# Expert tiles chosen by routing, in place of a dense expert pass, for 7 of 8 token chunks of a graph-attention and mixture-of-experts layer

### What is the reference?

```python
def reference(x, adj, Wq, Wk, Wg, bg, bias, W1, b1, W2, b2):     # x [4096,128], adj [4096,4096] int32
    f = layernorm(x)                                             # graph attention on the normalised rows
    att = softmax(where(adj > 0, cosnorm(f @ Wk.T) @ cosnorm(f @ Wq.T).T, -9e15), axis=1)
    has = (adj.sum(1) > 0)[:, None]
    x = x + 0.5 * where(has, att @ f, f) + 0.5 * f
    t = layernorm(x)                                             # 8 experts, each token to its best 2
    vals, ids = top_k(t @ Wg + bg + bias, 2)
    combine = (one_hot(ids, 8) * softmax(vals)[..., None]).sum(1)
    h = relu(einsum('td,edh->teh', t, W1) + b1)                  # hidden 256 for each expert
    return x + einsum('ted,te->td', einsum('teh,ehd->ted', h, W2) + b2, combine)
```

### What was edited?

Tokens of chunks 0 to 6 go only to their two experts. Chunks are taken in groups (0,1), (2,3), (4,5), (6). For each group TensorE and VectorE compute each token's slot in a list sorted by expert and padded to 128 for each expert (`count`, `route`), for the largest possible number of tiles: 23, 23, 23 and 15, in all 84. GpSimd writes the tokens' rows (a float16 and a bfloat16 half, 512 bytes) to these slots in DRAM with indirect DMAs, and SP reads them back transposed, four tiles at a time. TensorE and ScalarE load the expert's number of each tile into a register (`value_load`) and take the weights by it. Tile outputs go to DRAM, and indirect DMAs gather each token's two rows, which VectorE weights and adds (`mix`). SP first fills the 84 x 128 DRAM rows with zeros. `tiles(n)` are the tiles of step n: 64 lie in steps below 128 (one in a step, two in a step of chunk 7), and 20 in steps 128 to 147. Chunk 7 stays dense, after them.

```diff
+    GROUPS = ((0, 1), (2, 3), (4, 5), (6,))
+    NT = [SUB * len(g) for g in GROUPS]
+    TILES = [2 * n + E_N - 1 for n in NT]
...
         @block.sync
         def _(sp):
...
-            sp.wait_ge(wff_in, 32)
-            for q in range(NQ):
-                if q >= 2:
-                    sp.wait_ge(conv, QS * (q - 1))
-                load_adj(0, q)
...
+                sp.dma_start_transpose(out=xs[:, j % PT, :, 0:n * P],
+                                       in_=xs_d[g][k * P:(k + n) * P, :]).then_inc(xs_in[j % PT], 16)
...
+            sp.wait_ge(wff_in, 32)
+            load_adj(0)
+            load_adj(1)
+            sp.wait_ge(k2_set, 4)
+            for g in range(len(GROUPS)):
+                sp.dma_start(xs_d[g].rearrange("(t p) d -> p t d", p=P),
+                             xs[:, 0, 0:1, 0:2 * D].broadcast_to([P, TILES[g], 2 * D])).then_inc(cleared, 16)
+            for n in range(-4, STEPS + 2):
+                k = n // QS + 2
+                if n % QS == 0 and 2 <= k < C * NQ:
+                    sp.wait_ge(conv, QS * (k - 1))
+                    load_adj(k)
+                for m in tiles(n + 3):
+                    if m == 0 or PIECE_OF[m] != PIECE_OF[m - 1]:
+                        load_rows(PIECE_OF[m])
+                for j in piece_ends(n - 2):
+                    store_y(j)
...
         @block.gpsimd
...
             turns(pool, 0, turn)
...
+            for m, v in ((before, 1.0), (every, 1.0), (below, 1.0), (xs[:, 0, 0, 0:2 * D], 0.0)):
+                nc.gpsimd.memset(m if m.shape[-1] == 2 * D else m[:], v).then_inc(k2_set, 1)
...
+            def scatter(g):
+
+                pool.wait_ge(x2r_ok, GROUPS[g][-1] + 1)
+                pool.wait_ge(idx_ok, g + 1)
+                pool.wait_ge(cleared, 16 * len(GROUPS))
+                for i in range(NT[g]):
+                    for k in range(2):
+                        t = FIRST_NT[g] + i
+                        nc.gpsimd.indirect_dma_start(
+                            out=xs_d[g], out_offset=bass.IndirectOffsetOnAxis(ap=idx[:, k, t:t + 1], axis=0),
+                            in_=x2r[:, i // SUB, i % SUB, :], in_offset=None).then_inc(rows_out, 16)
...
         @block.scalar
...
-            def hidden(m, p, u):
...
+            def hidden(m, z):
+
+
+                e = act.value_load(owner[0:1, m:m + 1], min_val=0, max_val=E_N - 1)
                 act.wait_ge(z_ps, m + 1)
-                A.activation(h_f[:, u], ps_z[:], ACT.Relu, scale=1.0 / W_SCALE, bias=b1c[:, bass.ds(p, 1)]).then_inc(h_ok, 1)
-                act.wait_ge(h_ok, m + 1)
-                A.activation(h_h[:, u], h_f[:, u], ACT.Copy).then_inc(hh_ok, 1)
+                if m >= 2:
+                    act.wait_ge(hl_ok, m - 1)
+                for f in range(FB):
+                    mm = A.activation(h_f[:, m % 2, f * P:(f + 1) * P], z[:, f * P:(f + 1) * P], ACT.Relu,
+                                      scale=1.0 / W_SCALE, bias=b1c[:, bass.ds(e * FB + f, 1)])
+                mm.then_inc(h_ok, 1)
...
         @block.tensor
...
+            def hidden(m, z):
+
+
+                j, k = PIECE_OF[m], m - PIECE_OF.index(PIECE_OF[m])
+                if m in FIRST_TILE:
+                    pe.wait_ge(idx_ok, FIRST_TILE.index(m) + 1)
+                e = pe.value_load(owner[0:1, m:m + 1], min_val=0, max_val=E_N - 1)
+                if k == 0:
+                    pe.wait_ge(xs_in[j % PT], 16 * (j // PT + 1))
+                hi = xs_h[:, j % PT, 0, k * P:(k + 1) * P]
+                lo = xs_l[:, j % PT, 1, k * P:(k + 1) * P]
+                for f in range(FB):
+                    w = bass.ds((e * FB + f) * P, P)
+                    o = z[:, f * P:(f + 1) * P]
+                    M.matmul(o, w1h[:, w], hi, start=True, stop=False, skip_group_check=True)
+                    M.matmul(o, w1h[:, w], lo, start=False, stop=False, skip_group_check=True)
+                    mm = M.matmul(o, w1l[:, w], hi, start=False, stop=True, skip_group_check=True)
+                mm.then_inc(z_ps, 1)
+                return e
+
+            def project(m, e):
+
+                j, k = PIECE_OF[m], m - PIECE_OF.index(PIECE_OF[m])
+                if k == 0:
+                    pe.wait_ge(y_ev, j)
                 pe.wait_ge(hl_ok, m + 1)
...
+                o = ps_y[:, k, :]
+                M.matmul(o, ones3[:], b2_p[:, bass.ds(e, 1), :].rearrange("p a d -> p (a d)"),
+                         start=True, stop=False, skip_group_check=True)
+                for f in range(FB):
+                    d = bass.ds((e * FB + f) * D, D)
+                    w = slice(f * P, (f + 1) * P)
+                    M.matmul(o, h_h[:, m % 4, w], w2h[:, d], start=False, stop=False, skip_group_check=True)
+                    M.matmul(o, h_h[:, m % 4, w], w2l[:, d], start=False, stop=False, skip_group_check=True)
+                    mm = M.matmul(o, h_l[:, m % 4, w], w2h[:, d], start=False, stop=(f == FB - 1),
                                   skip_group_check=True)
                 mm.then_inc(y_ps, 1)
...
+                attend(n, p, u)
+                for m in tiles(n - 1):
+                    project(m, owners[m])
+                for m in tiles(n)[1:]:
+                    pe.wait_ge(h_ok, m)
+                    owners[m] = hidden(m, ps_z)
+
+            pe.wait_ge(e_ok, C * S)
+            for n in range(C * S, STEPS):
+                for m in tiles(n):
+                    pe.wait_ge(h_ok, m - 1)
+                    owners[m] = hidden(m, z_tail[n % 2])
+                for m in tiles(n - 1):
+                    project(m, owners[m])
...
         @block.vector
...
+            def hidden(m):
+
+                dve.wait_ge(h_ok, m + 1)
+                if m >= 4:
+                    dve.wait_ge(y_ps, m - 3)
+                V.tensor_copy(h_h[:, m % 4], h_f[:, m % 2])
+                dve.drain()
+                V.tensor_tensor(h_l[:, m % 4], h_f[:, m % 2], h_h[:, m % 4], ALU.subtract).then_inc(hl_ok, 1)
```

More of the change, by code:

```diff
@@ L40, in gnn_moe_layer @@
     B = E_N * FB
-    LAG = 2
-    MID, LATE = S // 2, 3 * S // 4
-    PREP = 4
+    LAST = C - 1
+    GROUPS = ((0, 1), (2, 3), (4, 5), (6,))
+    assert sum(GROUPS, ()) == tuple(range(LAST))
+    NT = [SUB * len(g) for g in GROUPS]
+    FIRST_NT = [sum(NT[:g]) for g in range(len(GROUPS))]
+    TILES = [2 * n + E_N - 1 for n in NT]
+    FIRST_TILE = [sum(TILES[:g]) for g in range(len(GROUPS))]
+    M_T = sum(TILES)
+    PT = 4
+    PIECE_OF, PIECE_AT = [], []
+    for g in range(len(GROUPS)):
+        for k in range(TILES[g]):
+            if k % PT == 0:
+                PIECE_AT.append((g, k, min(PT, TILES[g] - k)))
+            PIECE_OF.append(len(PIECE_AT) - 1)
+    N_P = len(PIECE_AT)
+    FIRST_PIECE = [PIECE_OF[m] for m in FIRST_TILE]
+    RESID, STATS, NORM, TURN_X, LOW_X, GATE, RANK, GEXP, WEIGH, COUNT, ROUTE = 0, 1, 3, 4, 5, 6, 7, 8, 9, 10, 11
+    UNIT = 2
+    LOW_B2 = 3 * S // 4
     FIRST = (0, SUB, 2 * SUB, 4 * SUB, 6 * SUB, T)
@@ L47, in gnn_moe_layer, with group_of, ends_group, tiles @@
     assert B == S and D == P and FB == PAIR
+    def group_of(c):
+        return next(g for g, cs in enumerate(GROUPS) if c in cs)
+    def ends_group(c):
+        return c < LAST and GROUPS[group_of(c)][-1] == c
+    at_step = {}
+    ready = 0
+    for g in range(len(GROUPS)):
+        left = list(range(FIRST_TILE[g], FIRST_TILE[g] + TILES[g]))
+        c0 = GROUPS[g][-1] + 1
+        n0, rate = ((c0 + 1) * S + LOW_X, 1) if c0 + 1 < LAST else ((c0 + 1) * S + LOW_X, 2)
+        n0 = max(n0, ready)
+        while left:
+            c, p = divmod(n0, S)
+            if n0 >= C * S:
+                take = 1
+            elif p in (TURN_X, GATE) or (p == COUNT and ends_group(c - 1)):
+                take = 0
+            else:
+                take = rate
+            at_step[n0] = left[:take]
+            left = left[take:]
+            n0 += 1
+        ready = n0
+    STEPS = ready
+    N_MAIN = sum(len(v) for n, v in at_step.items() if n < C * S)
+    TURN_7, GATE_7 = C * S + 8, C * S + 11
+    def tiles(n):
+        return at_step.get(n, [])
+    STEP_OF = {m: n for n, ms in at_step.items() for m in ms}
+    def piece_ends(n):
+        return [PIECE_OF[m] for m in tiles(n) if m + 1 == M_T or PIECE_OF[m + 1] != PIECE_OF[m]]
     with ExitStack() as ctx:
@@ L137, in gnn_moe_layer @@
         unit_t_last = [unit_t[0], ps_z[:].bitcast(BF16)]
-        y_of = [ps_y[:], ps_o[:, 0:2, :].rearrange("p s (h d) -> p (s h) d", d=D)]
+        y_of = [ps_o[:, 0:2, :].rearrange("p s (h d) -> p (s h) d", d=D), ps_y[:]]
+        z_tail = [ps_s[:, 1, 0:CH], ps_s[:, 1, CH:2 * CH]]
+        xs_d = [nc.dram_tensor(f"xs_rows{g}", (TILES[g] * P, 2 * D), BF16, kind="Internal").ap()
+                for g in range(len(GROUPS))]
+        ys_d = [nc.dram_tensor(f"ys_rows{g}", (TILES[g] * P, D), F32, kind="Internal").ap()
+                for g in range(len(GROUPS))]
         x_in = [sem(f"x_in{i}") for i in range(4)]
@@ L199, in gnn_moe_layer @@
         done = sem("done")
```

(269 more changed lines are left out.)

359 lines of the change are left out of this document (186 added, 173 removed).

### What did one profiled run look like?

One profiled execution on the slowest core, in us unless ns is written; L12 is line 12 of the kernel. 1 busy time (PEld: TensorE's weight loads), 2 busy tenths in 40 slices (PEclk: granted clock), 3 DMA queues, 4 the chain that ended last, 5 costly groups with the idle time before them and its releaser, 6 DMA issues.

```text
span 680.2 us, 16982 instructions
## 1 busy us (share of the span) xinstructions
PE 634.0 (93%) x7131; PEld 467.7 (69%) x7251; DVE 517.5 (76%) x1144; ACT 467.4 (69%) x589; POOL 55.2 (8%) x52
## 2 busy tenths in 40 slices
PE   3575999999999999999999999999999999999997
PEld 2354777777777767777677767777677777776565
DVE  6988577767786787767876787667876778767997
ACT  2577786666676767767677666766667667677685
POOL 4785000000000000000000000000000000000000
PEclk9979999999999999999999999999999999999999
DMA  9600453454333332133333333232333334200000
GB/s 255 248 1 1 161 208 129 138 189 171 125 125 125 125 124 90 59 110 119 125 125 124 125 125 119 63 108 94 117 126 124 126 124 137 66 2 1 18 17 16
DMA packets 27739, 74.65 MB, mean 110 GB/s; under 512 B 1272, under 2 KB 10768, under 8 KB 27664
## 3 DMA queue, kind: packets, MB, share of 16 engines
q1 hardware_dynamic: 25280, 71.31, 30.3%
q10 hardware_dynamic: 2384, 2.26, 1.2%
HBM read 71.46 MB, written 2.10 MB: 108 GB/s over the span
## 4 chain that ended last, share of the span: by engine, by line
PE 82%; DVE 8%; ACT 4%; issue 3%; DVEq 2%; DMA 1%; POOL 0%; ACTq 0%
PE ps_o L512 8%; PE ps_o L516 8%; PE ps_o L514 8%; PE ps_s L456 8%; PE ps_s L451 8%; PE ps_s L454 7%; PE ps_s L455 7%; PE ps_z L526 5%; PE ps_y L539 4%; PE ps_y L540 3%; PE ps_y L541 3%; PE ps_z L524 3%; PE ps_y L533 2%; DVE e_l L737 1%; ACT e_h L351 1%
## 5 line engine op out<-in xcount | busy, mean ns | idle before, releaser
L737 DVE TENSOR_TENSOR e_l<-e_f,e_h 128x1024 bf16<-128x1024 f32 x128 | 156.8, 1225 | 83.5 <-ACT e_h L351 80.6
L512 PE MATMUL ps_o<-xa,e_h 128*128 128x129 f16 x1024 | 180.8, 221 | 0.0
L516 PE MATMUL ps_o<-xa,e_l 128*128 128x129 f16 x1024 | 180.8, 220 | 0.0
L514 PE MATMUL ps_o<-xl,e_h 128*128 128x128 bf16 x1024 | 180.6, 219 | 0.0
L357 ACT ACTIVATE w_in<-ps_z,b1c 128x512 f32<-128x512 f32 x96 | 66.0, 687 | 129.8 <-PE ps_z L526 129.8
L347 ACT ACTIVATE e_f<-ps_s 128x1024 f32<-128x1024 f32 x128 | 129.3, 1011 | 26.6 <-PE ps_o L516 22.9
L351 ACT ACTIVATE e_h<-e_f 128x1024 f16<-128x1024 f32 x128 | 135.3, 1057 | 3.8
L451 PEld LDWEIGHTS ps_s<-mask_i,noedge 128*128 128x128 bf16 x1024 | 77.5, 98 | 55.4 <-ACT kqh L329 2.6
L512 PEld LDWEIGHTS ps_o<-xa,e_h 128*128 128x128 f16 x1024 | 100.1, 98 | 16.5 <-issue 3.4
L514 PEld LDWEIGHTS ps_o<-xl,e_h 128*128 128x128 f16 x1024 | 100.6, 98 | 12.4
L451 PE MATMUL ps_s<-mask_i,noedge 128*128 128x128 bf16 x1024 | 99.4, 220 | 2.4 <-ACT kqh L329 2.4
(11 more groups left out here) (152 smaller groups left out, 909.9 us busy)
## 6 DMA issues: line engine op xcount, KB each, us to landing
adj_in<-in_adj_dram SPq DMA_DIRECT2D x32, 2048.0 KB, 8.6
base<-in_x_dram SPq DMA_DIRECT2D x4, 512.0 KB, 7.1
out_dram<-base SPq DMA_DIRECT2D x8, 256.0 KB, 7.1
w_in<-in_L_ffn_W_dram ACTq DMA_DIRECT2D x1, 1024.0 KB, 9.4
wkq_in<-in_L_gnn_Wk_dram ACTq DMA_DIRECT2D x1, 64.0 KB, 3.8
wkq_in<-in_L_gnn_Wq_dram ACTq DMA_DIRECT2D x1, 64.0 KB, 5.6
b_p<-b_s ACTq DMA_DIRECT2D x3, 2.0 KB
b_in<-in_L_ffn_b_dram ACTq DMA_DIRECT2D x1, 8.0 KB, 5.9
```

The lines of the kernel that those rows point to most:

```text
L512: M.matmul(ps_o[:, s, 0:D + 1], e_h[:, u, w], tile(xa, j), start=False, stop=False, skip_group_check=True)
L514: M.matmul(ps_o[:, s, 0:D], e_h[:, u, w], tile(xl, j), start=False, stop=False, skip_group_check=True)
L516: mm = M.matmul(ps_o[:, s, 0:D + 1], e_l[:, u, w], tile(xa, j), start=False, stop=True, skip_group_check=True)
L737: V.tensor_tensor(e_l[:, u], e_f[:, u], e_h[:, u], ALU.subtract).then_inc(el_ok, 1)
```

### How fast was the old version?

| what | value |
|---|---|
| time, median of 3 runs | 683.24 us (681.41 to 683.91) |
| time of the profiled execution; its span | 682.22 us; 680.2 us |
| PE busy | 634.0 us, 93% of the span |
| DVE, ACT, POOL busy | 517.5, 467.4, 55.2 us |
| chain that ended last | PE 82%, DVE 8%, ACT 4% |
| HBM read, written | 71.46 MB, 2.10 MB |

### Did it help?

The edit saved 4.8% of the run time.

The changed kernel takes 649.58 us (median of 4 runs, 649.3 to 650.57), against 683.14 us for the kernel before (4 runs, 681.41 to 683.91): ratio 0.9515, 95% interval 0.9494 to 0.9536, 33.6 us less.

The account below looks back on a forecast made before the run. TensorE was taken to bound the kernel: 504 us start and bare steps, 79 step tiles, 40 tail tiles, 25 dense blocks, 5 last store make 653 us; with 12 us of fill wait, 666 us was predicted, range 620 to 722 us.

Parts of the forecast that it names:

- Pace of the bare step, 3.4 us: Attention steps without experts: 32 steps between 68.5 and 177.2 us take 3.4 us each; start plus 128 steps gives 504 us.
- Register loads, 0.5 us for each tile: Every tile: register load and register addresses cost TensorE 0.5 us it cannot hide; 64 tiles in steps at 1.23 us, 79 us.
- The strongest way to a slower kernel, register loads of 1.5 us a tile in the steps,: Steps: register loads and addresses cost TensorE 1.5 us a tile, 64 us more, ending near 725 us; chance of slower 0.33.
- The zero fill of the scratch rows, in the queue ahead of the third adjacency load, 12 us: Early steps: fill starts near 72 us, takes some 23 us, delays the load from about 90 to 105 us; 12 us added.
- 20 tiles of the tail at 2 us each, 40 us: Tail: ScalarE, VectorE and TensorE hand each of 20 tiles on, some 2 us each, 40 us.
- 16 dense blocks at 1.56 us, 25 us: After the tail's tiles: 16 dense blocks at the earlier tail's pace of 1.56 us each, 25 us.
- The gathers on GpSimd should hide in their slack: Gathers of tile outputs on GpSimd, like routing on VectorE, should hide in the engines' slack; no time added.

### Why the direction was right and the size was not

**The main cause.** The change is faster because TensorE's array time sets the attention steps and the change takes most of the experts' share out of them. With TensorE's part of the dense blocks in the steps cut to 128 of their 512 tokens, in the kernel before, 682.4 us became 604.7 us, though ScalarE and VectorE did all that they did before. In the changed kernel the steps take 482.2 us instead of 553.3 (71.1 us less). The rest of the trace shows where 37.9 us of that went back: the stretch behind the last step grew from 58.4 to 96.3 us.

- *Chance and direction.* The prediction gave 666 us (its terms add up to 665) in 620 to 722 us and called faster likelier; 649.58 us lies inside, 16 us below. That it came so near is in part luck, as two large errors partly cancel: it put about 526 us on the steps with the wait in them, where 482.2 us were measured from the first to the last subtraction, and 70 us on what follows, where 96.3 were.
- *Pace of the bare step, 3.4 us: mis-sized.* It divided by 32 the time from the start of the attention to the first projection, which comes at the end of the 33rd step. Steps without experts are 3.1 us apart, and with the work at a chunk's end 3.23 us on average (from 68.5 to 171.8 us over 32 steps): over 128 steps some 22 us too much.
- *Register loads, 0.5 us for each tile: mis-sized in the steps.* A step with a tile is 0.9 us longer than one without, not 1.23. With the experts fixed when the program is built, and so no register loads on TensorE and ScalarE, it is 0.9 us longer too: the 46 tiles that ride one to a step gave back 0.9 us in all, 0.02 us each. The reading is that TensorE has attention matmuls queued there while the load is under way. Where tiles ride two to a step and on the way into the tail, 6.9 us went with the loads, and 8.1 us between the tail's 20 tiles, 0.4 us each, in part perhaps through the clock, which was 0.86 there without the loads and 0.57 with them.
- *The strongest way to a slower kernel, register loads of 1.5 us a tile in the steps,* did not come about for this reason. (By the prediction's own terms it would have ended near 730 us, not 725.)
- *The zero fill of the scratch rows, in the queue ahead of the third adjacency load, 12 us: right in kind, half in size.* VectorE waited 7.1 us for that load, and with the fill spread over two chunks the kernel took 643.55 us, 6.0 less. The fill had been issued from 65.5 us on, not from 72.
- *20 tiles of the tail at 2 us each, 40 us: right in size.* They took 43.4 us from first to last start. The granted clock was 0.57 there on average (it moved between 1.00, 2.4 GHz, and 0.50, 1.2 GHz); matmuls first ran slower at 562.6 us, after TensorE had stood idle for 0.64 us ahead of 560.4 us and for 1.11 us, waiting for VectorE, ahead of 562.1 us. With unread matmuls added to hold the clock at 0.96 to 1.00, the tiles took 42.6 us and the kernel 1.7 us less, though these matmuls can have taken back some of the gain.
- *16 dense blocks at 1.56 us, 25 us: mis-sized.* From the first matmul of chunk 7's dense pass to its last addition it was 38.5 us. The next point explains 8.1 us of it; 30.4 us, 1.9 us a block, were left.
- *"The gathers on GpSimd should hide in their slack": this step failed.* There were buffers for two gathered pairs only (a pair is two blocks of 128 tokens, so four gathers), and VectorE emptied the ninth's while it was already in the dense pass of chunk 7. GpSimd stood still for 28.6 us and then needed most of the dense pass for its last 16 gathers, whose starts are 1.33 us apart on average (618.0 to 638.0 us). With the same additions placed earlier the kernel took 642.36 us, 7.2 less. The trace has the end of it, GpSimd and then VectorE in the changed kernel:

```profile
638.00 1.16 POOL L498 DMA_INDIRECT xt_yg<-ys_rows,idx  x1 [0.30 <-issue]
```

```profile
641.11 1.44 DVE L1043 SCALAR_TENSOR_TENSOR base<-xt_yg,gw,base 128x128 f32<-128x128 f32 x4 [1.73 <-DMA xt_yg<-ys_rows,idx]
```

The Trainium skill, page "Perfetto Trace Analysis", section "DMA Instruction — SWDGE (GPSIMD)", says that the end shown for such an instruction is that of writing its descriptors, not of moving the data. The trace agrees: the last gather's instruction ends at 639.2 us, and the addition that waits for its rows starts only at 641.1 us.

The 96.3 us behind the last subtraction are 8.1 us to the tail's first tile, 44.7 to the first matmul of the dense pass, 38.5 to the last addition and 5.0 to the end. Of the 37.9 us given back, 7.2 are the late additions, and 10.9 went when the register loads were taken out (2.8 ahead of the first tile and 8.1 between the tiles, the clock's part not told apart). The rest was not taken apart by a run. By the trace it is the work itself: the tail now holds 20 tiles that wait for one another and behind them 16 dense blocks, where it held 32 dense blocks that kept TensorE busy for 47.2 of 54 us.

### What carries over to other kernels?

Count a saving of the bounding engine where it is bound: here matmuls taken out of full steps were worth 0.81 of every 0.98 us of array time, while the last tiles, with no other work beside them, cost about 2.1 us each for 0.73 us of matmuls. A register load cost next to nothing where the stream had work queued (0.02 us a tile), and up to 0.4 us a tile where it had run dry. When work goes through gathers, check which later instruction frees their buffers: two buffers freed late cost 7.2 us here.

### What was not expected of the hardware?

- A register load and register addresses on TensorE and ScalarE cost 0.02 us a tile where one tile rides among attention matmuls, and up to 0.4 us in the tail.
- The granted clock fell to 0.50 in parts of the tail (570 to 580 and 590 to 600 us), and holding it at 0.96 to 1.00 with unread matmuls brought 1.7 us in all.
- An indirect DMA of 128 rows occupied GpSimd for 0.94 to 1.33 us in the tail, and the next began 0.30 us later. Scatters beside the steps did not slow them: four steps from 234.6 us on, with scatters, took 3.33, 3.91, 3.22 and 2.99 us, and the same four of chunk 1, without, 3.33, 3.91, 3.21 and 3.00.
